# Two layers of 16-head attention on one core: prologue, gate, ACT copy order, and the layout of q's operands in DRAM

### What is the reference?

```python
def _L0_xattn_ref(q, k, v, Wq, Wk, Wv):          # layer 0
    qp, kp, vp = relu(q @ Wq.T), relu(k @ Wk.T), relu(v @ Wv.T)
    E = 8 ** -0.5 * einsum('bqhd,bkhd->bhqk', qh, kh)     # split in 16 heads
    return einsum('bhqk,bkhd->bqhd', softmax(E), vh)

def _L0_ffn_ref(hidden_states, ...):             # layer 1
    h = relu(hidden_states.mean(axis=1) @ gw1.T + gb1)
    top_vals, top_idx = top_k(h @ gw2.T + gb2, 2)
    gates = softmax(top_vals)
    # _svd_moe: x @ Wm.T + gated sum over 2 experts of ((x @ V) * S) @ U + b
    q, k, v = _svd_moe(..q..) * 8 ** -0.5, _svd_moe(..k..), _svd_moe(..v..)
    ctx = softmax(q k^T) v                       # 16 heads again
    return _svd_moe(ctx, oWm, oU, oS, oV, ob, top_idx, gates)

x = x + _L0_xattn_ref(_layernorm(x), ctx_1024, ctx_1024, Wq, Wk, Wv)
x = x + _L0_ffn_ref(_layernorm(x), ...)
```

### What does the change do?

Seven things are done at once.

- q's parts are stored once each, by half of the chunk (b), part, feature and head, in 512-byte pieces (one DMA of 384 KB in place of two of 512 and 256 KB); the fetch repeats them into the six slots with four DMAs whose rows are 8 KB contiguous in DRAM and in SBUF. The rows of the weights that make q and k are reordered (feature before head).
- ctx is read so that a partition's 4 tokens are contiguous (2 KB); the copy that follows the transposes restores the order.
- The 12 later weights are transposed within the prologue's chunk 1 into four banks and copied in seven larger copies, in place of one by one after chunk 2.
- Six of the twelve small vector loads go to ACT's queue; ctx of chunk 2, x of chunk 3 and the vectors move behind the weights. The DMA of the first maximum rows goes to ACT's queue.
- The maximum's rows are moved by four DMAs in place of one.
- On ACT, `products(a, 1)` (the copy that feeds the last transposes of a step) goes ahead of `values(v)`, and `z_turned` ahead of both.
- The gate uses bank `av[1]` and is spread over steps 11 and 12 (18 and 19); its steps' other work keeps the usual order.

```diff
+    c_d = ctx_in.rearrange("(c n) t f -> c (n t) f", c=NC)
+    qpd = [nc.dram_tensor(f"q_parts_dram{k}", [2, PARTS, DH, H, TOK // 2], bf16, ...) for k in range(2)]
+    kpd = [nc.dram_tensor(f"k_parts_dram{k}", [SLOTS, DH, H, TOK], bf16, ...) for k in range(2)]
+    TURNED = ((3, 11), (4, 5, 6, 7), (8, 9, 10), (12, 13, 14))
+    COPIES = ((0, 3, 1), (0, 11, 1), (1, 4, 1), (1, 5, 3), (2, 8, 3), (3, 12, 1), (3, 13, 2))
+    BY_HEAD = ("wq", "wk", "qW", "kW", "qU", "kU")
...
+        GATES_END = {12: 0, 19: 1}
...
             def put_q(c):
-                slots = qpd[c.k].rearrange("h d s t -> (h d) s t")
-                sp.dma_start(slots[:, 0:4, :].rearrange("f (r s) t -> f r (s t)", r=2),
-                             qpart[c.k][:, 0:2, :].rearrange("f s (r t) -> f r (s t)", r=1).broadcast_to([128, 2, 2 * TOK])
-                             ).then_inc(d_qput[c.k], 16)
-                sp.dma_start(slots[:, 4:6, :], qpart[c.k][:, 0:3:2, :]).then_inc(d_qput[c.k], 16)
+                sp.dma_start(qpd[c.k].rearrange("b s d h t -> (d h) (b s) t"),
+                             qpart[c.k][:].rearrange("f b s t -> f (b s) t")).then_inc(d_qput[c.k], 16)
...
                 def get_q():
-                    sp.dma_start(qst[c.r][0:ROWS].rearrange("r h p t -> r h (p t)"),
-                                 qpd[c.k].rearrange("h d s (b t) -> (d s b) h t", b=2)).then_inc(d_qget[c.r], 16)
+                    for b in range(2):
+                        rows, parts = qst[c.r][ROWS // 2 * b:ROWS // 2 * b + ROWS // 2], qpd[c.k][b]
+                        sp.dma_start(rows[0:4 * DH].rearrange("r h p t -> r (h p t)"),
+                                     parts[0:2].rearrange("(o s) d h t -> o (s d) (h t)", o=1).broadcast_to(
+                                         [2, 2 * DH, H * TOK // 2])).then_inc(d_qget[c.r], 16)
+                        sp.dma_start(rows[4 * DH:6 * DH].rearrange("r h p t -> r (h p t)"),
+                                     parts[0:3:2].rearrange("s d h t -> s d (h t)")).then_inc(d_qget[c.r], 16)
...
             def shift_in(c):
+                for e in range(4):
+                    sp.dma_start(max_rows(c, e), max_source(c, e)).then_inc(d_shift[c.k], 16)
...
             load(Chunk(1))
-            load(Chunk(2))
+            load_x(Chunk(2))
             for n in range(3, NW):
                 weight(n, d_w)
+            load_ctx(Chunk(2))
+            load_x(Chunk(3))
             vectors()
-            load_x(Chunk(3))
...
-            shift_in(Chunk(0))
...
         def _(act):
+            vectors()
+            first_weights()
...
+                if j == 1:
+                    other_weights()
...
             maxT(Chunk(0))
+            act.wait_ge(mT_ok, 1)
+            for e in range(4):
+                nc.scalar.dma_start(max_rows(Chunk(0), e), max_source(Chunk(0), e)).then_inc(d_shift[0], 16)
...
                 exps(a, 6, 7)
-                if t is not None and s.gate is not None:
-                    maxT(t)
-                if of(v, 0):
-                    values(v)
                 if of(d, 0):
                     z_turned(d)
                 products(a, 1)
+                if of(v, 0):
+                    values(v)
...
         def _(pe):
             for j in range(3):
...
                 cross_queries(c)
+                if j == 1:
+                    other_weights()
                 if j < 2:
                     values(c, c)
 
-            pe.wait_ge(q_r, 3)
-            pe.wait_ge(k_r, 3)
-            pe.wait_ge(d_w, 16 * (NW - 3))
             pe.wait_ge(c_tri, 1)
-            turn_weights(range(3, NW))
+            pe.wait_ge(w_done, W_DONE)
             for u in range(8):
                 scores(Chunk(0), u)
...
                 times_values(a, 1)
                 if s.gate is not None:
-                    gate_logits(s.gate)
+                    gate_hidden(s.gate, a)
...
+                if s.gate_end is not None:
+                    gate_turned(s.gate_end, a)
                 times_values(a, 2)
                 times_values(a, 3)
                 shifted(a, 4)
                 shifted(a, 5)
+                if t is not None:
+                    maxT(t)
                 if s.gate is not None:
-                    gate_turned(s.gate)
-                    gate_over(s.gate)
-                    scores(t, 6)
-                    scores(t, 7)
-                elif t is not None:
-                    maxT(t)
+                    pe.wait_ge(g_act, 1 + 2 * s.gate)
+                if s.gate_end is not None:
+                    pe.wait_ge(g_dve, 15 + 15 * s.gate_end)
                 turn(a, 0)
...
+                if s.gate is not None:
+                    gate_logits(s.gate, a)
                 times_values(a, 4)
```

More of the change, by code:

```diff
@@ L108, in xattn_ffn_kernel @@
         cT = [sb(f"cT{k}", [128, TOK]) for k in range(RING)]
-        qpart = [sb(f"qpart{k}", [128, PARTS, TOK], bf16) for k in range(2)]
+        qpart = [sb(f"qpart{k}", [128, 2, PARTS, TOK // 2], bf16) for k in range(2)]
         kpart = [sb(f"kpart{k}", [128, PARTS, TOK], bf16) for k in range(2)]
@@ L219, in __init__, with max_rows, max_source @@
                 self.layer = self.att.layer
-                self.gate = GATES.get(g)
+                self.gate, self.gate_end = GATES.get(g), GATES_END.get(g)
         def of(c, layer):
             return c is not None and c.layer == layer
+        def max_rows(c, e):
+            return qst[c.r][ROWS:ALL_ROWS, 4 * e:4 * e + 4].rearrange("r j p q -> r (j p) q")
+        def max_source(c, e):
+            return mxT[c.k][:, e // 2, S * (e % 2):S * (e % 2) + S]
         STEPS = [Step(g) for g in range(2 * NC)]
@@ L434, in low_part @@
                     pool.wait_ge(put[c.k], c.u * stores)
-                nc.gpsimd.tensor_copy(part[c.k][:, order[0], :], rest[:]).then_inc(mid, 1)
+                if which == "q":
+                    mid_part, low = part[c.k][:, :, order[0], :], part[c.k][:, :, order[1], :]
+                    left = rest[:].rearrange("f (b t) -> f b t", b=2)
+                else:
+                    mid_part, low, left = part[c.k][:, order[0], :], part[c.k][:, order[1], :], rest[:]
+                nc.gpsimd.tensor_copy(mid_part, left).then_inc(mid, 1)
                 pool.wait_ge(mid, c.n + 1)
-                nc.gpsimd.tensor_tensor(part[c.k][:, order[1], :], rest[:], part[c.k][:, order[0], :],
-                                        ALU.subtract).then_inc(lo, 1)
+                nc.gpsimd.tensor_tensor(low, left, mid_part, ALU.subtract).then_inc(lo, 1)
             def low_parts(c):
@@ L513, in _, with vectors @@
         def _(act):
-            def weights(names):
-                for n in names:
-                    act.wait_ge(w_ps, n + 1)
-                    nc.scalar.activation(wT[:, n, :], pa[n % 2][:, 0:128], ACT.Copy,
-                                         scale=SCALE if NAMES[n] in SCALED else 1.0).then_inc(w_done, 1)
+            def vectors():
+                nc.scalar.dma_start(gw1_nat[:], gw1).then_inc(d_vec, 16)
+                nc.scalar.dma_start(vb_bc[:], vb[None, :].broadcast_to([128, D])).then_inc(d_vec, 16)
+                nc.scalar.dma_start(ob_bc[:], ob[None, :].broadcast_to([128, D])).then_inc(d_vec, 16)
+                nc.scalar.dma_start(gb1_c[:], gb1[:, None]).then_inc(d_vec, 16)
+                nc.scalar.dma_start(gw2T[0:GH, :], gw2.rearrange("e g -> g e"), allow_slow_non_contiguous=True).then_inc(d_vec, 16)
+                nc.scalar.dma_start(gw2T[GH:GH + 1, :], gb2[None, :]).then_inc(d_vec, 16)
@@ new lines, in weight_scale, with copy_weights, first_weights @@
+            def weight_scale(n):
+                return SCALE if NAMES[n] in SCALED else 1.0
+            def copy_weights(n, count, turned):
+                weights = wT[:, n:n + count, :].rearrange("p n f -> p (n f)")
+                if NAMES[n] in BY_HEAD:
+                    weights, turned = weights.rearrange("p (d h) -> p h d", h=H), turned.rearrange("p (h d) -> p h d", h=H)
+                nc.scalar.activation(weights, turned, ACT.Copy, scale=weight_scale(n)).then_inc(w_done, 1)
+            def first_weights():
+                for n in range(3):
+                    act.wait_ge(w_ps, n + 1)
+                    copy_weights(n, 1, pa[n % 2][:, 0:128])
@@ L521, in ctx_turned, with other_weights @@
+            def other_weights():
+                act.wait_ge(w_ps, 3 + len(TURNED))
+                for group, n, count in COPIES:
+                    col = 128 * TURNED[group].index(n)
+                    copy_weights(n, count, (s1 + s2)[group][:, col:col + 128 * count])
+                act.wait_ge(w_ps, 4 + len(TURNED))
+                nc.scalar.activation(gw1T[:], s1[0][:, 256:256 + GH], ACT.Copy, scale=1.0 / S).then_inc(w_done, 1)
             def ctx_turned(c):
                 act.wait_ge(cT_ps, c.n + 1)
-                nc.scalar.copy(cT[c.r][:], pa[1][:]).then_inc(cT_ok, 1)
```

(90 more changed lines are left out.)

75 lines of the change are left out of this document (28 added, 47 removed).

### Where does the old version spend its time?

How to read it: one execution, slowest core, us unless ns; L and a number is a source line. 1 busy time by engine, 2 the same in 40 slices (tenths; PEclk the granted TensorE clock), 3 DMA queues, 4 the chain that set the end, 5 groups by cost and what they waited for, 6 DMA issues and landing times.

```text
span 702.1 us, 23499 instructions
## 1 busy us (share of the span) xinstructions
PE 617.4 (88%) x9754; PEld 443.6 (63%) x9754; DVE 471.2 (67%) x1254; ACT 329.9 (47%) x662; POOL 216.7 (31%) x324
## 2 busy tenths in 40 slices
PE   4453988888888887898999989999999999999996
PEld 2233666666666665665666756776667667776884
DVE  5632777777777756677777757766767676676752
ACT  5321667777776774645444332333323333233361
POOL 6810344444444443332222220222202221022010
PEclk9755999999999997999999999999999999999997
DMA  6798598989998784768688817866578555784311
GB/s 147 196 244 212 157 240 225 242 214 251 238 242 240 214 214 124 192 163 210 174 212 214 202 58 169 215 161 171 135 176 213 150 164 135 197 198 139 66 35 31
DMA packets 183971, 126.05 MB, mean 180 GB/s; under 512 B 11150, under 2 KB 171566, under 8 KB 183854
## 3 DMA queue, kind: packets, MB, share of 16 engines
q1 hardware_dynamic: 183842, 124.37, 68.4%
q10 hardware_dynamic: 24, 0.20, 0.2%
HBM read 64.05 MB, written 58.72 MB: 175 GB/s over the span
## 4 chain that ended last, share of the span: by engine, by line
PE 72%; ACT 7%; DMA 6%; issue 6%; SPq 5%; DVE 3%; POOL 0%; ACTq 0%; DVEq 0%; POOLq 0%
PE ps_s L1046 16%; PE ps_av L1080 10%; PE ps_s L1066 7%; PE ps_a L985 4%; PE ps_a L986 4%; PE ps_av L1089 3%; PE ps_a L1014 3%; PE ps_a L1029 2%; PE ps_a L975 2%; PE ps_a L1008 2%; PE ps_a L981 2%; PE ps_a L993 2%; PE ps_a L1015 2%; PE ps_a L1030 2%; DMA q_parts_dram<-qpart 2%
## 5 line engine op out<-in xcount | busy, mean ns | idle before, releaser
L601 ACT ACTIVATE prob<-ps_s 128x512 f32<-128x512 f32 x256 | 143.8, 597 | 128.3 <-PE ps_s L1066 128.2
L747 DVE TENSOR_REDUCE mx<-ps_s 128x8 f32<-128x512 f32 x256 | 164.8, 686 | 44.6 <-PE ps_s L1046 41.7
L1046 PE MATMUL ps_s<-kbd,qst 96*64 96x128 bf16 x2048 | 143.5, 293 | 15.5 <-ACT mxT L586 10.1
L1046 PEld LDWEIGHTS ps_s<-kbd,qst 96*64 96x64 bf16 x2048 | 104.4, 125 | 57.7 <-issue 36.6
L1066 PEld LDWEIGHTS ps_s<-qst,kbd 102*128 102x128 bf16 x2048 | 87.0, 118 | 43.6 <-issue 38.4
L1066 PE MATMUL ps_s<-qst,kbd 102*128 102x64 bf16 x2048 | 92.6, 200 | 10.0 <-DMA qst<-mxT 9.6
L435 POOL CAST qpart<-q_rest 128x512 bf16<-128x512 f32 x32 | 19.6, 611 | 230.9 <-DVE q_rest L725 230.9
L1080 PEld LDWEIGHTS ps_av<-prob,vbd 128*18 128x18 f32 x4096 | 60.2, 98 | 35.9 <-issue 19.7
L1080 PE MATMUL ps_av<-prob,vbd 128*18 128x64 f32 x4096 | 82.0, 221 | 0.1
L777 DVE TENSOR_TENSOR att<-ps_av,rden 64x128 f32<-64x128 f32 x256 | 73.9, 289 | 4.8
L608 ACT COPY av_sb<-ps_av 128x512 f32<-128x512 f32 x64 | 37.6, 588 | 62.0 <-PE ps_av L1080 61.9
(11 more groups left out here) (123 smaller groups left out, 952.9 us busy)
## 6 DMA issues: line engine op xcount, KB each, us to landing
kbd<-k_parts_dram SPq DMA_DIRECT2D x64, 384.0 KB, 6.4
qst<-q_parts_dram SPq DMA_DIRECT2D x32, 768.0 KB, 7.3
q_parts_dram<-qpart SPq DMA_DIRECT2D x32, 512.0 KB, 3.3
k_parts_dram<-kpart SPq DMA_DIRECT2D x32, 384.0 KB, 3.4
k_parts_dram<-kpart SPq DMA_DIRECT2D x32, 256.0 KB, 3.3
q_parts_dram<-qpart SPq DMA_DIRECT2D x32, 256.0 KB, 4.1
x<-in_x_dram SPq DMA_DIRECT2D x16, 256.0 KB, 6.0
ctx_sb<-in_ctx_dram SPq DMA_DIRECT2D x16, 256.0 KB, 5.9
```

The costliest lines, as they stand in the source:

```text
L601: nc.scalar.activation(prob[n % 4].rearrange("p h t -> p (h t)"), s2[n % 2][:], ACT.Exp).then_inc(exp_ok, 1)
L747: nc.vector.tensor_reduce(mx[:, 2 * g:2 * g + 2, :].rearrange("q b (g p) -> q g b p", p=NP)[:, :, :, p], s1[unit % 2][:].rearrange("q (g b ...
L1046: last = nc.tensor.matmul(s1[unit % 2][S * a:S * a + S, 128 * j:128 * j + 128], qst[c.r][0:ROWS, h, p, :], kbd[c.r][0:ROWS, h, :, p], star ...
```

### How long did it take before?

| | before |
|---|---|
| median of 3 runs | 702.17 us |
| profiled execution | 703.83 us, span 702.1 us |
| PE / PEld / DVE / ACT / POOL busy | 617.4 / 443.6 / 471.2 / 329.9 / 216.7 us |
| PE on the chain that ended last | 72% |
| DMA moved | 126.05 MB, mean 180 GB/s |
| first score pass L1046 | 2048 matmuls, 143.5 us |
| fetch of q's operands | x32, 768.0 KB, median 7.3 us to landing |
| store of q's parts | x32 of 512.0 KB and x32 of 256.0 KB |

### What was expected?

The prediction took TensorE to bound the steps and transfers the prologue. From 702 us it took 17 (prologue), 15 (layer 0) and 5 (gate) to reach 665 us, between 650 and 681.

### Faster or slower?

Change in run time: +31.6%.

The changed kernel takes 921.08 us (920.67 to 921.46, 4 runs) against 699.27 us for the kernel before in the same comparison: a ratio of 1.316, with an interval of 1.305 to 1.326. It is slower by 222 us, where 665 us was forecast.

A forecast was written before the change was run, and what follows sets the result against it.

The forecast's parts named there:

- The q fetch in 8 KB rows, with half the bytes stored, shortens each chunk's round: Prologue: claimed to help bring the first step to about 50 us, within the 17 us won; no size of its own.
- the transfers move fewer bytes and shouldn't hold a step: Layer 0: claimed that transfers would not delay any step; no us given.
- The forecast's other side: Every step: 8 KB q rows spread badly over DMA engines, 2 us lost in each of 29 steps, about 723 us; chance 0.02.
- The maximum itself had been ready long before: Prologue: the first maximum's rows, on ACT's queue, no longer wait for chunk 2; step 0 at about 50 us, 17 us won.
- the first store starts 2 to 3 us sooner: Prologue: vectors taken off the queue let the first store start 2 to 3 us sooner, within the 17 us won.
- The copy that feeds the last transposes ahead of values, 15 us won in layer 0: Layer 0: TensorE's scores cover the copy, 1.5 us for each of some 13 steps, 19 us, less perhaps 4 us.
- Some wait comes back: Layer 0: VectorE, busy 14.6 of 20 us, returns perhaps 4 us of the 19 us, leaving 15 us won.
- About 5 us at the gate: Gate: waits of 3.8 and 2.4 us plus the maxima that follow, spread over two steps, about 5 us won.
- the three terms: Gains claimed in three places: prologue 17 us, layer 0 15 us, gate 5 us; nothing expected in layer 1.

### Why was the prediction wrong?

**The cause.** The changed kernel (921 us in place of 699, where 665 was forecast) fetches q's operands with DMAs that are dealt out over the DMA engines by the outermost dimension of their access pattern, and that dimension is 2 on the DRAM side (two copies of 16 rows, or two parts of 8 rows). So 2 of 16 engines carried 768 KB per chunk: 12.6% of the engines busy, 52 GB/s, 18.7 us from issue to landing, where the old fetch took 7.3 us. The chain of waits goes from such a fetch through the scores, their maxima and the split of k to SyncE, which needs 7.8 us to issue two stores of k's parts while q's rows still move, then through the store of q's parts to another such fetch: 26.1 us a step in layer 0 in place of 18.6. This is shown from both sides: with these DMAs cut so that their outermost dimensions are 16, 16, 8 and 8, and nothing else touched, the kernel took 696.3 us in place of 921; with the new layout alone in the old kernel it took 945.6 us (one run).

The Trainium skill states this rule: in DMA: Bandwidth & Descriptors, under "Rules for kernel authors", it says that the slowest dimension of size over 1 sets the number of engines, and names a leading zero-stride broadcast as a case that confines a DMA to at most as many engines as there are copies. The trace agrees, with 2.0 engines of 16.

**"The q fetch in 8 KB rows, with half the bytes stored, shortens each chunk's round", and "the transfers move fewer bytes and shouldn't hold a step": this step failed.** The sum has no term for it. The forecast priced the transfers by bytes and by the size of a piece, and never asked how many engines a DMA would get. The forecast's other side named this very thing, rows of 8 KB that spread badly over the engines, and priced it at 2 us a step (723 us, with a chance of 0.02). The mechanism was there; its size was 7.5 us a step in layer 0, and the chance was far too low. The diff showed the number: a source of `[2, 16, 4096]`. Its price could have been worked out from the trace of before as a bound: with the engines full they moved 211 GB/s, 13 GB/s each, so two of them would need up to 30 us for 768 KB. By the rate of 52 GB/s it came out at 15 us, since pieces of 8 KB went at 26 GB/s per engine when two engines worked alone.

The step fails even with the fetch spread. With the new layout and a spread fetch in the old schedule the kernel took 719.4 us against 703.6, so the layout costs 16 us then, 12 of them before the first chunk's attention is done. In the changed kernel the spread fetch takes 696.3 us, and the old layout 675.6. Part of the reason is seen. With all engines busy, 8 KB rows to neighbouring partitions moved 143 GB/s where 512-byte pieces to 96 rows moved 211, and the DMAs of 8 rows leave engines out: for 75 of the 231 us in which such pieces were under way there were 8 or 9 at a time. Pieces of 8 KB are not slow by themselves: one DMA of 96 such rows, with all engines busy, moved 236 GB/s. But that fetch landed in 7.6 us, no better than 7.1 us with small pieces, and its kernel took 689.0 against 675.6 us, with three stores more to issue. What these 13 us are was not tried, nor was the layout of k's parts apart from q's, which went with q's in every run.

**"The maximum itself had been ready long before", so that step 0 begins at about 50 us and 17 us are won: this reading failed too.** Moving the DMA of the first maximum's rows off SyncE's queue could win only what it had waited there. The copy to `mxT` that feeds this DMA is the first of the 32 in each line, at 52.7 us in the kernel before, and at 50.1 us with q's layout put back and the rest as changed:

```profile
L586 ACT COPY mxT<-ps_s x32: 366/368/372, 52.7 to 672.8; 96x256 bf16<-96x256 bf16 x32
```

```profile
L618 ACT COPY mxT<-ps_s x32: 368/371/377, 50.1 to 649.1; 96x256 bf16<-96x256 bf16 x32
```

In the kernel before it ended at 53.1 us and the DMA was issued at 58.1: 5 us, not 17. In the other, the maxima stood behind the turned weights and a clearing of `kbd` (3.5 us) on VectorE, and came only 2.6 us sooner; issuing four DMAs in place of one then took until 54.7 us, and the last landed 8.4 us later beside the other chunks' transfers, as 8.8 us before. So step 0 begins at 63.3 us in place of 67.0, 3.7 us sooner. A queue of its own did not give the DMA engines of its own. That the first store starts 2 to 3 us sooner did hold: SyncE issues k's at 18.6 us in place of 21.8. In the changed kernel as it is, the term is a loss: step 0 begins at 76.8 us, after TensorE had stood 20.5 us for the q fetch of chunk 1. That fetch could be issued only from 47.5 us on, since a store of k's parts issued at 28.2 us landed only 17.8 us later, behind the q fetch of chunk 0.

**"The copy that feeds the last transposes ahead of values, 15 us won in layer 0": right.** With that order alone put back, on top of the spread fetch, the kernel was 13.3 us slower (709.6 against 696.3), and TensorE's wait of up to 1.5 us a step for the copy was back, 19.3 us in 13 waits; the profiled executions put 13.8 us of the loss in 15 steps of layer 0. "Some wait comes back" held too, though not on VectorE as the forecast had it: with the old q layout TensorE waits 14.7 us for q's fetch, a wait of 0.9 us before. So transfers hold steps even with the old layout, once the other waits are gone.

**"About 5 us at the gate": not measured by itself.** The waits before the transposes and scores of the gate fell from 3.8 + 2.4 us to 2.9 us in all, 3.3 of the 5 us, and the second half of the execution, from the last pooled sum to the end, is 5.2 us shorter with q's layout put back. How much of it is the gate's was not tried.

**The sum.** Everything but q's layout is worth 27 us (675.6 against 702.8), where the three terms said 37. The prologue gave 3.7 us of its 17; the 15 steps of layer 0, the first gate among them, are 16.4 us shorter, and what follows them 5.2 us. The layout costs the rest: 921.1 - 675.6 = 245.5 us.

**The clock took a share.** While TensorE stands idle in its wait for q's fetch, its granted clock falls: 0.99 at 219 to 221 us, 0.50 (1.2 GHz) at 221 to 234 us, of which TensorE worked 5.9 us, and 1.00 (2.4 GHz) again at 235 to 241 us, where it worked without a pause. Over the kernel the mean is 0.83 in place of 0.94, and TensorE's busy time 641.5 us in place of 617.4 for the same 9754 matmuls. That is 24 us at most of the loss, and it goes with the waits: with the spread fetch the profiled execution has a mean of 0.955 and the loss is gone.

```profile
219.00:221.00 2.00, 0.00 (x0) 0.00 (x0) 1.45 (x6) 2.00 (x6) 1.84 (x4) 0.99 0.17 68
221.00:234.00 13.00, 5.88 (x88) 5.14 (x88) 2.58 (x4) 1.26 (x3) 2.47 (x6) 0.50 0.40 131
235.00:241.00 6.00, 6.00 (x110) 4.75 (x105) 5.01 (x12) 5.55 (x11) 0.73 (x1) 1.00 0.97 221
```

(Each row of this view by stretches gives the busy time of TensorE, its weight loads, VectorE, ScalarE and GpSimd, then the granted clock, the DMA share and GB/s.)

### What carries over to other kernels?

Before pricing a DMA by bytes and piece size, read the outermost dimension of both its sides: a copy loop, a broadcast or a choice of 2 parts put outermost gave the transfer two engines here, and it then held up all that queued behind it. When contiguity is bought with an outer dimension below 16, cut the DMA so that rows are outermost again, and ask whether the larger pieces are worth anything: here 512-byte pieces over 96 rows landed as soon as 8 KB rows did, and kept the kernel 13 to 21 us ahead. In a trace, a DMA share that holds near k/16 while work waits is the sign of k engines: 12.6% was two. And before a DMA is moved to another queue for being late, read when its data were ready: that bounds the gain, here 5 us where 17 were forecast.

### What did the runs show of the hardware that was not expected?

- Pieces of 8 KB moved at 26 GB/s per engine when two engines worked alone (52 GB/s at 12.6% of 16 engines). All 16 engines busy with them moved 236 GB/s, 15 GB/s each, in one DMA of 96 rows, and 143 GB/s, 9 GB/s each, in DMAs of 16 and 8 neighbouring rows. One piece took a mean of 357, 513 and 781 ns in the three kernels. In the last it made little difference how many were under way: 817 ns with 7 to 9 pieces under way, 794 ns with 15 or more. Whether neighbourhood in SBUF, in DRAM or the number of DMAs is what counts was not tried.
- Transfers behind a two-engine DMA on the same queue pay for it, though 14 engines are free: x's load took 18.3 us to land in place of 6.0 us, by the medians of the two pages. The Trainium skill says in DMA: Bandwidth & Descriptors, "Queues, rings and completion order", that each engine consumes the descriptors of its ring in order; if x's load is dealt out over all 16, two of its shares come after q's rows. The landing of 18.3 us agrees, and it was 9.6 us in layer 0 of the run with the spread fetch.
- SyncE's issues are held as well. The longest for each of the three stores of k's parts took 10.5, 7.2 and 7.1 us with the two-engine fetch, and 0.4, 1.8 and 1.9 us with the spread one. What in the queue holds them is not shown.
- Storing half the bytes (384 KB in place of 768) bought no time: its store landed in a median of 5.1 us, where those of before took 3.3 and 4.1 us. In 100 to 220 us of the run with the spread fetch it still took 4.2 us. What sets it was not tried.
